# A two-layer graph transformer on eight cores: W loaded first, a small copy on ScalarE, part of a softmax's scaling on GpSimd, the last store on ScalarE's queue, and new instruction orders

## The chip, the cores and the metric

The kernel runs on all 8 cores of one Trainium2 chip. Each core takes 8 of the 64 graphs and has all the weights; the cores exchange nothing. The metric is the device time in microseconds of the slowest core. The engines of a core are named as the profile names them: PE (TensorE), ACT (ScalarE), DVE (VectorE), POOL (GpSimd), SP (SyncE, which here only issues DMAs). Each engine runs its instructions in the order in which they are written; a wait holds everything behind it on that engine.

## The reference

Every graph has 128 nodes with 256 features, and one adjacency matrix is shared by all. Cut to what matters:

```python
h = max(layernorm(x), 0)                        # first layer: a graph attention (GAT)
hw = h @ W;  s1, s2 = hw @ a1, hw @ a2
e = leaky_relu(s1[:, None] + s2[None, :], 0.2) * adj
att = softmax(e, axis=-1)                       # the scaling of p0 is this softmax's division
x1 = x + elu(att @ hw + beta * hw)
h = max(layernorm(x1), 0)                       # second layer: 8 heads of 32
q, k, v = split(h @ w_qkv)
p = softmax(where(adj == 0, -inf, q @ k.T / sqrt(32)))
o = (p @ v) @ w_proj + b_proj
out = x1 + o + layernorm(o) * gamma + beta2
```

## The kernel before, in words

A unit u (0 to 7) is one graph; two units make a group g (0 to 3). There are no loops over units: each engine's stream is written out by hand as a list of small steps, `step(u)` or `step(g)`, and each step waits on semaphores for what it needs and increments one when it is done. The tables at the top of the file (`turns(...)`) hold the place of each unit in the order in which a step is taken, because a semaphore is waited for by that count. PSUM has eight banks, and a table (`Z_BANK`, `HW_BANK`, ...) says which bank each product of each unit uses; a `wait_ge` written among PE's steps holds PE until an earlier owner of a bank has been read.

The steps of a unit, in the order of the data:

- x is loaded by SP's queue (units 0 and 1 alone, then groups 1 and 2, lines 271 and 274) and ACT's queue (group 3, line 687). ACT's queue also issues, first of all, the vector a (`a_sb`, line 683), then W (`wx`, 684), the adjacency, beta, x of group 3 and w_qkv.
- `layer_stats`, `layer_moments` (DVE, 919, 925) give the mean and the variance, `add_eps` and `inverse_std` (POOL, 1261, 1274) the reciprocal deviation. `centred` (DVE 931 or POOL 1279) subtracts the mean, `z_turn(0, u)` (PE, 354) transposes, `h_copy` (ACT, 706) applies the maximum with 0.
- `w_turn` (PE, 331) transposes W, `w_t_copy` (ACT, 700) copies the result out of PSUM, `a_turn` (PE, 322) and `a_copy` (DVE, 882) do the same with a, `w_times_a` (PE, 339) multiplies them, and `wa_copy` (DVE, 887) puts the two columns W a beside W, so that one product (`gat_product`, PE, 360) gives hw, s1 and s2 together. For units 0 and 1 the product without these columns goes ahead (`gat_product_without_sums`), and the two columns follow (`gat_sums`).
- `hw_copy` (ACT, 719), `s2_turn` (PE, 379), `leaky` (ACT, 723), `e0_masked` (DVE, 951: mask and row maximum), `negate_max_0` (DVE, 958), `p0_exp` (ACT, 729: exponential and row sum), `inverse_0` (DVE, 964), `p0_scale` (ACT, 735: p0 times the reciprocal sum), `p0_turn` (PE, 383), `p0_t_copy` (DVE, 969, which adds beta on the diagonal), `att0` (PE, 387), `h_exp` (ACT, 739), `elu_low`, `elu_high` (DVE, 975, 981), which gives x1.
- The second layer norm: `layer_stats(1, u)` and so on, `norm` (DVE 937 or POOL 1285), `z_turn(1, u)`, `h_high` (ACT, 712) and `h_low` (DVE, 944), which split h into two parts of lower precision; w_qkv is split likewise by `wq_high` (ACT, 692) and `wq_low` (DVE 900 or POOL 1249).
- Per group `q_product`, `k_product`, `v_product` (PE, 313, 12 matmuls of 256 columns each) and their copies out of PSUM (ACT 743 to 751 or DVE 986 to 994).
- Per unit `scores` (PE, 437), and by halves s of four heads `maxima` (DVE, 1004), `p_exp` (ACT, 761, four exponentials with row sums), `p_turn` (PE, 445), `p_t_copy` (ACT 769 or DVE 1012); then `inverse` (DVE, 1016), `inv_spread` (POOL 1296 or DVE 1020), `inv_turn` (PE, 473), `inv_copy` (ACT 773 or DVE 1024), `av` (PE, 462), `normalise` (DVE, 1032), `proj` (PE, 478 and 481).
- The last layer norm: `layer_stats(2, u)`, `layer_moments(2, u)`, `centre`, `residual` (DVE, 1037, 1044), `add_eps`, `inverse_std`, `scale_y`, `add_residual` (POOL, 1302, 1307; for unit 7 one DVE step, `result`, 1051), and `store` (SP, 294). `x1_beta` (POOL, 1291) prepares what `residual` adds.

`keep_warm(bank, n)` (PE, 487) issues n matmuls of 512 columns on a zeroed tile whose result nobody reads. All stores are on SP's queue, the last two in the order 7, 6.

Of the kernel before, what the change touches and what calls it, by code (L numbers as in the profile page):

```python
# [5 lines left out]
ALU = mybir.AluOpType  # L6
# [8 lines left out]
P = 128  # L15
# [6 lines left out]
def turns(*order):  # L22
# [16 lines left out]
POOL_RESULTS = turns(0, 1, 4, 3, 2, 5, 6)
DVE_RESULTS = turns(7)  # L40
INV_REP_POOL = turns(0, 1, 2, 4, 5, 6, 7)
INV_REP_DVE = turns(3)
GAT_PRODUCTS = turns(1, 0, 3, 2, 5, 4, 7, 6)
S2_TURNS = turns(1, 0, 3, 2, 5, 4, 7, 6)
P0_TURNS = turns(1, 0, 3, 2, 5, 4, 7, 6)
ATT0S = turns(1, 0, 3, 2, 4, 5, 7, 6)
Q_PRODUCTS = turns(0, 1, 2, 3)
K_PRODUCTS = turns(0, 1, 2, 3)
SCORES = turns(0, 1, 3, 2, 4, 5, 6, 7)
P_TURNS = turns((0, 0), (0, 1), (1, 0), (3, 0), (1, 1), (3, 1), (2, 0), (4, 1), (5, 0), (2, 1), (4, 0), (5, 1), (6, 0), (6, 1), (7, 1), (7, 0))  # L50
V_PRODUCTS = turns(1, 0, 2, 3)
INV_TURNS = turns(1, 3, 0, 2, 4, 6, 5, 7)
AVS = turns(0, 1, 3, 2, 4, 5, 6, 7)
PROJS = turns(0, 1, 4, 2, 3, 5, 6, 7)
HS = turns(0, 1, 3, 2, 4, 5, 7, 6)
HW_COPIES = turns(1, 0, 3, 2, 5, 4, 7, 6)
LEAKYS = turns(1, 0, 2, 3, 5, 4, 7, 6)
P0_EXPS = turns(1, 0, 2, 3, 5, 4, 6, 7)
P0_SCALES = turns(1, 0, 2, 3, 4, 5, 7, 6)
WQ_HIGHS = turns(0, 1, 2)  # L60
H_EXPS = turns(1, 0, 3, 2, 4, 5, 7, 6)
H_HIGHS = turns(1, 0, 2, 3, 4, 5, 6, 7)
P_EXPS = turns((0, 0), (0, 1), (1, 1), (1, 0), (3, 1), (3, 0), (2, 1), (2, 0), (4, 0), (4, 1), (5, 0), (5, 1), (6, 1), (6, 0), (7, 1), (7, 0))
MASKED_E0 = turns(1, 0, 2, 3, 5, 4, 7, 6)
MAXIMA_0 = {1: 1, 0: 2, 2: 3, 3: 3, 4: 4, 5: 4, 6: 5, 7: 5}
INVERSES_0 = {1: 1, 0: 2, 2: 3, 3: 3, 4: 4, 5: 4, 6: 5, 7: 5}
P0_T_COPIES = turns(1, 0, 3, 2, 5, 4, 7, 6)
ELU_LOWS = turns(1, 0, 3, 2, 4, 5, 7, 6)
X1S = turns(1, 0, 3, 2, 4, 5, 7, 6)
H_LOWS = turns(1, 0, 2, 3, 4, 5, 6, 7)  # L70
MAXIMA = turns((0, 0), (0, 1), (1, 1), (1, 0), (3, 1), (3, 0), (2, 1), (2, 0), (4, 0), (4, 1), (5, 0), (5, 1), (6, 1), (6, 0), (7, 1), (7, 0))
INVERSES = turns(0, 1, 3, 2, 4, 5, 6, 7)
NORMALISED = turns(0, 1, 3, 2, 4, 5, 6, 7)
CENTRES = turns(0, 1, 4, 2, 3, 5, 6, 7)
# [37 lines left out]

def gat_transformer(nc, x, adj, gat_w, gat_a, gat_beta, w_qkv, w_proj, b_proj, ln_gamma, ln_beta, out):
# [14 lines left out]
    with ExitStack() as ctx:  # L128
# [116 lines left out]
        p0_ready, p0_turned, p0_t_ready, att0_done = sem("p0_ready"), sem("p0_turned"), sem("p0_t_ready"), sem("att0_done")  # L245
# [22 lines left out]
        def _(sp):  # L268
# [38 lines left out]
        def _(pe):  # L307
# [1103 lines left out]
```

## Time and profile before

| what | value |
|---|---|
| runs of the kernel before | 86.12 and 91.51 us, median 88.81 |
| the profiled execution | 86.67 us |
| span of its slowest core (core 4) | 84.9 us |
| spans of the 8 cores | 81.6 to 84.9 us |
| busy on core 4: PE, DVE, ACT, POOL | 74.2, 65.2, 58.7, 41.5 us |

The span runs from the first to the last instruction of a core; the execution's own time has 1.77 us more around it. A start in a row is in us from the span's start. A matmul's duration in a row includes its way through the array; what the next one has to wait is the distance between starts.

### The profile page before, as it was taken

How to read it: one execution, taken by the hardware profiler on the slowest of the kernel's cores; microseconds unless marked ns; L12 is line 12 of the kernel's file. 1: busy time of each engine (PE TensorE's matmuls, PEld its weight loads, DVE VectorE, ACT ScalarE, POOL GpSimd, SP SyncE). 2: the span in 40 equal slices, each digit the busy share in tenths (PEclk: the TensorE clock that was granted, in tenths of full speed). 3: DMA queues.
4: the chain of work that ended last, by engine and by line, in shares of the span. 5: the costliest groups of instructions: out<-in, count | busy, mean ns of one | idle time of the engine just before them, and what ended most of it. 6: DMA issues, size and time to landing. Idle time of an engine off the chain costs nothing.

```text
span 84.9 us, 2109 instructions; the slowest of 8 cores (81.6 to 84.9 us)
## 1 busy us (share of the span) xinstructions
PE 74.2 (87%) x656; PEld 58.8 (69%) x656; DVE 65.2 (77%) x298; ACT 58.7 (69%) x223; POOL 41.5 (49%) x88
## 2 busy tenths in 40 slices
PE   4984999998997887899999999999999999999300
PEld 1323798865665874889898879888988788968100
DVE  3340325989999799999896877999999999755960
ACT  0330406799998654999999999799748799971000
POOL 5193009940375397028501009216276067998750
PEclk9999999999999999999999999999999999999985
DMA  1589714280000000000000000000101001011103
GB/s 31 176 226 274 238 75 120 40 88 4 8 4 0 0 0 0 0 0 0 8 0 0 8 0 8 0 0 4 62 0 49 20 0 66 8 62 62 62 0 124
DMA packets 3525, 3.87 MB, mean 46 GB/s; under 512 B 310, under 2 KB 3258, under 8 KB 3514
## 3 DMA queue, kind: packets, MB, share of 16 engines
q1 hardware_dynamic: 2548, 2.36, 10.7%
q10 hardware_dynamic: 966, 1.38, 5.4%
q8 instruction: 5, 0.08, 0.4%
q14 instruction: 6, 0.05, 0.2%
HBM read 2.69 MB, written 1.05 MB: 44 GB/s over the span
## 4 chain that ended last, share of the span: by engine, by line
PE 64%; ACT 9%; DVE 9%; DMA 7%; issue 3%; POOL 2%; ACTq 1%; DVEq 0%
PE bank L313 17%; PE bank L445 7%; DMA wx<-in_L_gnn_W_dram 7%; PE bank L481 7%; PE score L437 6%; PE bank L462 4%; PE bank L360 3%; PE bank L387 3%; ACT hw L719 3%; PE bank L354 2%; DVE e L951 2%; PE bank L478 2%; PE bank L473 2%; DVE z L937 2%; ACT p L729 2%
## 5 line engine op out<-in xcount | busy, mean ns | idle before, releaser
L761 ACT ACTIVATE p<-masked,neg_max 128x128 f32<-128x128 f32 x64 | 24.8, 393 | 0.4 <-DVE neg_max L1004 0.4
L1004 DVE CUSTOM_DVE_ANT_0 masked<-score,mask_add 128x128 f32<-128x128 f32 x64 | 14.3, 284 | 1.0 <-PE score L437 0.8
L761 ACT ACTIVATION_READ_ACCUMULATOR p<-masked,neg_max 128x1 f32 x64 | 12.3, 192 | 0.0
L1274 POOL TENSOR_TENSOR rstd<-var_eps,minus_half 128x1 f32<-128x1 f32 (+1 forms) x18 | 11.0, 611 | 1.4
L1291 POOL TENSOR_TENSOR xs<-x,lnb_m 128x512 f32<-128x512 f32 x4 | 5.1, 1287 | 8.7 <-DVE x L981 8.6
L313 PE MATMUL bank<-h_hi,wq_lo 128*128 128x256 f32 x28 | 8.4, 299 | 0.8 <-DVE h_lo L944 0.8
L360 PE MATMUL bank<-wx,h 128*128 128x258 f32 (+2 forms) x36 | 8.3, 366 | 0.0
L481 PE MATMUL bank<-wp,inv_t 128*128 128x256 f32 x32 | 8.1, 379 | 0.0
L445 PE MATMUL bank<-ident,p 128*128 128x128 f32 x52 | 7.8, 276 | 0.1
L313 PE MATMUL bank<-h_lo,wq_hi 128*128 128x256 f32 x28 | 7.8, 280 | 0.0
L313 PE MATMUL bank<-h_hi,wq_hi 128*128 128x256 f32 x28 | 7.8, 280 | 0.0
L919 DVE BATCH_NORM_STATS2 stats<-xs 128x6 f32<-128x256 f32 x8 | 3.2, 420 | 5.3 <-DMA xs<-in_x_dram 5.3
L487 PE MATMUL bank<-warm 128*128 128x512 bf16 x13 | 6.1, 592 | 1.2 <-DVE warm L1054 1.2
L1296 POOL COPY inv_rep<-inv_sum 128x256 f32<-128x256 f32 x7 | 2.8, 398 | 8.8 <-DVE inv_sum L1016 8.8
L1279 POOL TENSOR_SCALAR z<-xs,moments 128x256 f32<-128x256 f32 x3 | 3.6, 1199 | 7.2 <-DVE moments L925 7.2
L360 PEld LDWEIGHTS bank<-wx,h 128*128 128x128 f32 x36 | 6.4, 202 | 0.8 <-ACT h L706 0.2
L445 PEld LDWEIGHTS bank<-ident,p 128*128 128x128 f32 x52 | 5.8, 141 | 1.1 <-issue 0.5
L354 PE MATMUL bank<-ident,z 128*128 128x128 f32 x26 | 5.7, 305 | 1.0 <-DVE z L937 0.7
L1261 POOL TENSOR_TENSOR var_eps<-moments,eps 128x1 f32<-128x1 f32 (+1 forms) x18 | 3.7, 204 | 5.2 <-DVE moments L925 5.2
L313 PEld LDWEIGHTS bank<-h_hi,wq_lo 128*128 128x128 f32 x28 | 5.3, 189 | 1.3 <-issue 1.2
L481 PEld LDWEIGHTS bank<-wp,inv_t 128*128 128x128 f32 x32 | 5.5, 190 | 0.5
L437 PE MATMUL score<-k,q 32*128 32x128 f32 x128 | 5.8, 296 | 0.0
(141 smaller groups left out, 211.2 us busy)
## 6 DMA issues: line engine op xcount, KB each, us to landing
out_dram<-exp_h SPq DMA_DIRECT2D x8, 128.0 KB, 1.7
wq<-in_L_gnn_w_qkv_dram ACTq DMA_DIRECT2D x1, 768.0 KB, 9.5
xs<-in_x_dram SPq DMA_DIRECT2D x2, 256.0 KB, 7.3
xs<-in_x_dram SPq DMA_DIRECT2D x2, 128.0 KB, 3.2
wx<-in_L_gnn_W_dram ACTq DMA_DIRECT2D x1, 256.0 KB, 6.3
xs<-in_x_dram ACTq DMA_DIRECT2D x1, 256.0 KB, 8.0
wp<-in_L_gnn_w_proj_dram SPq DMA_DIRECT2D x1, 256.0 KB, 3.3
lnb<-in_L_gnn_ln_beta_dram SPq DMA_DIRECT2D x1, 128.0 KB, 4.4
```

What stands on the lines that cost most here:

```text
L313: mm = pe.matmul(dst, lhs(i, c), rhs(j, c), start=(n == 0), stop=(n == 3 * C - 1))
L354: mm = pe.transpose(bk[Z_BANK[k][u]][:, c * N:(c + 1) * N], z[u][:, c * P:(c + 1) * P], ident[:, :])
L360: mm = pe.matmul(bk[HW_BANK[u]][:, first:last], h[g][:, c, b * N:(b + 1) * N], wx[:, c, first:last], start=(c == 0), stop=(c == C - 1))
L437: mm = pe.matmul(bk[j][:, c * N:(c + 1) * N], q[g][rows, c, tok], k[g][rows, c, tok], start=True, stop=True)
L445: mm = pe.transpose(dst[:, i, :], p[u % NP][:, s * HC + i, :], ident[:, :])
L481: mm = pe.matmul(dst, o_t[u][:, c * N:(c + 1) * N], wp[:, c, :], start=False, stop=(c == C - 1))
L487: pe.matmul(bk[bank][:, :], warm[:, 0:P], warm[:, :], start=True, stop=True)
L761: ins = act.activation(p[u % NP][:, at, :], masked[u % 2][:, at, :], ACT.Exp, scale=-1.0, bias=neg_max[u][:, s, j, c:c + 1], accum_out=sum ...
L1004: ins = dve.tensor_tensor_reduce(masked[u % 2][:, s * HC + j * C + c, :], src[:, j, c, :], mask_add[:, :], 1.0, HIGHEST, ALU.add, ALU.min, ...
L1261: pool.tensor_tensor(var_eps[k][g][:, cols], moments[k][g][:, cols, 1], eps[:, cols], ALU.add).then_inc(eps_added[k], 1)
L1274: pool.tensor_tensor(rstd[k][g][:, cols], var_eps[k][g][:, cols], minus_half[:, cols], ALU.pow).then_inc(rstd_ready[k], 1)
L1291: pool.tensor_tensor(xs[g][:, :, :], x1[g][:, :, :], lnb_m1[:, :].unsqueeze(1).broadcast_to([P, PAIR, D]), ALU.add).then_inc(x1b_ready, 1)
```

## The change

In words: (1) ACT's queue issues W before a. (2) PE's stream opens with 8 warming matmuls in place of 5, then W's transposes; `z_turn(0, 0)` and `a_turn` come behind W; there are 16 warming matmuls as before, elsewhere. (3) `a_copy` and `wa_copy` go from DVE to ACT. (4) `p0_scale` of units 1, 5 and 7 goes from ACT to POOL, with a semaphore of its own. (5) Unit 7 is stored by ACT's queue, at the end of ACT's stream. (6) The shares move: `centred` on POOL for 2 units in place of 3, `norm` on POOL for 6 in place of 4, `wq_low` on POOL for two parts in place of one, `inv_spread` on POOL for 3 units in place of 7, `v_copy` on DVE for 2 groups in place of 1, `p_t_copy` on DVE for 5 halves in place of 6, `inv_copy` on DVE for 4 units in place of 2. (7) Every stream has a new order (units mostly 0, 1, 2, ... where they were 1, 0, 3, 2, ...), and the banks are dealt out anew. The computation is the same.

```diff
-WQ_LOW_POOL = turns(2)
-WQ_LOW_DVE = turns(0, 1)
+P0_POOL = turns(1, 5, 7)
+P0_ACT = turns(0, 2, 3, 4, 6)
+WQ_LOW_POOL = turns(0, 2)
+WQ_LOW_DVE = turns(1)
...
             def p0_turn(u):
-                pe.wait_ge(p0_ready, P0_SCALES[u])
+                if u in P0_POOL:
+                    pe.wait_ge(p0_pool, P0_POOL[u])
+                else:
+                    pe.wait_ge(p0_act, P0_ACT[u])
...
             pe.wait_ge(warm_ready, 1)
-            keep_warm(7, 5)
+            keep_warm(7, 8)
+            w_turn()
+            pe.wait_ge(pool_const, 1)
+            keep_warm(5, 1)
+            z_turn(0, 0)
+            keep_warm(6, 1)
             a_turn()
-            pe.wait_ge(pool_const, 1)
-            keep_warm(6, 3)
-            z_turn(0, 0)
-            keep_warm(5, 1)
-            w_turn()
-            pe.wait_ge(h_ready, HS[0])
-            keep_warm(6, 2)
+            keep_warm(4, 2)
             z_turn(0, 1)
+            w_times_a()
             gat_product_without_sums(0)
-            w_times_a()
+            pe.wait_ge(wa_ready, 1)
+            keep_warm(6, 1)
             gat_product_without_sums(1)
             pe.wait_ge(wa_ready, 1)
+            gat_sums(0)
             gat_sums(1)
-            gat_sums(0)
...
+            p_turn(7, 0)
+            pe.wait_ge(inv_t_act, INV_T_ACT[6])
             p_turn(7, 1)
-            pe.wait_ge(p_t_act, P_T_ACT[6, 0])
-            inv_turn(5)
-            v_product(3)
-            pe.wait_ge(o_t_ready, NORMALISED[5])
-            proj(5)
-            p_turn(7, 0)
-            av(6)
+            pe.wait_ge(o_t_ready, NORMALISED[6])
+            proj(6)
+            pe.wait_ge(p_t_act, P_T_ACT[7, 1])
             inv_turn(7)
             av(7)
-            pe.wait_ge(o_t_ready, NORMALISED[6])
-            proj(6)
             pe.wait_ge(o_t_ready, NORMALISED[7])
             proj(7)
...
+            act.dma_start(wx[:, :, 0:D], gat_w.rearrange("(c p) f -> p c f", p=P)).then_inc(w_loaded, 16)
             act.dma_start(a_sb[:, :], gat_a.rearrange("(i d) a -> i (d a)", i=2)).then_inc(a_loaded, 16)
-            act.dma_start(wx[:, :, 0:D], gat_w.rearrange("(c p) f -> p c f", p=P)).then_inc(w_loaded, 16)
...
+            def a_copy():
+                act.wait_ge(a_turned, 1)
+                act.activation(a_t[:, :, :], bk[WA_BANK][:, 0:2 * C].rearrange("p (c i) -> p c i", i=2), ACT.Copy).then_inc(a_t_ready, 1)
...
+            def store(u):
...
+                act.dma_start(out[u, :, :], y[u][:, :]).then_inc(out_stored, 16)
+
+            w_t_copy()
+            a_copy()
             h_copy(0)
-            w_t_copy()
             h_copy(1)
+            wa_copy()
+            hw_copy(0)
             hw_copy(1)
-            hw_copy(0)
...
             inv_copy(7)
+            store(7)
...
+            def p0_scale(u):
+                g, b = of(u)
+                pool.wait_ge(inv0_ready, INVERSES_0[u])
+                pool.tensor_scalar(p0[u][:, :], p0[u][:, :], inv_sum0[g][:, b:b + 1], 1.0, ALU.mult, ALU.mult).then_inc(p0_pool, 1)
...
             scale_y(6)
+            add_residual(6)
             add_eps(2, 7)
             inverse_std(2, 7)
-            add_residual(6)
```

The orders of the stretch that the prediction walks through, as the changed streams have them: PE up to `p_turn(0, 0)` takes both `gat_sums`, then the first layer with the units in the order 0, 1, 3, 2, 4, 5, 7, 6, then q(0), `att0(5)`, k(0), v(0), `scores(0)`, `att0(7)`, `att0(6)`, k(1), q(1), v(1), `scores(1)`, q(2), `p_turn(0, 1)`, `p_turn(0, 0)`. ACT takes k(1), q(1), `h_high(5)`, `h_high(4)` and only then its first `p_exp`. DVE takes `mask` just ahead of the first `maxima`. POOL takes `centred(7)` and behind it `p0_scale(1)`; `p0_scale(5)`, `wq_low(0)`, `wq_low(2)` one behind the other; and `x1_beta(1)`, `x1_beta(3)` behind `norm(4)`.

## Rows read from the trace of the kernel before

**Rows 1.** Spans and granted clock of all cores, two of them.
```profile
core 0: 81.6 us, clock 0.989
core 4: 84.9 us, clock 0.985
```

**Rows 2.** The chain that ended last, core 4: start, us, what.
```profile
0.72 0.55 ACTq L683
1.31 6.30 DMA wx<-in_L_gnn_W_dram
```

**Rows 3.** Windows, core 4: length, busy of PE, PEld, DVE, ACT, POOL, clock, DMA.
```profile
34.00:78.00 44.00, 43.75 (x492) 37.67 (x492) 39.30 (x206) 39.04 (x165) 20.71 (x42) 1.00 0.05 17
```

**Rows 4.** Core 0: W's transposes (min/median/max ns, starts) and the first hw copies.
```profile
L331 PE MATMUL bank<-ident,wx x4: 272/273/273, 5.9 to 6.2; 128*128 128x128 f32 x4
...
10.13 0.92 ACT L719 ACTIVATE hw<-bank,rstd 128x258 f32<-128x258 f32 x2 [2.58 <-PE bank L360]
```

**Rows 5.** The same two of core 4.
```profile
L331 PE MATMUL bank<-ident,wx x4: 421/421/475, 7.7 to 8.4; 128*128 128x128 f32 x4
...
13.38 0.92 ACT L719 ACTIVATE hw<-bank,rstd 128x258 f32<-128x258 f32 x2 [2.91 <-PE bank L360]
```

**Rows 6.** DMA, core 4, 0 to 3 us, ACT's queue: packets, MB, share.
```profile
q10 hardware_dynamic: 4, 0.00, 0.2%
```

**Rows 7.** Timeline of PE, core 4: start, us, line, what, count.
```profile
8.57 1.06 PE L487 MATMUL bank<-warm 128*128 128x512 bf16 x2
9.42 0.64 PE L354 MATMUL bank<-ident,z 128*128 128x128 f32 x2
9.85 1.40 PE L360 MATMUL bank<-wx,h 128*128 128x256 f32 x4
11.09 0.95 PE L339 MATMUL bank<-a_t,w_t 128*128 128x2 f32 x8
```

**Rows 8.** Groups by line and form, core 4: busy, mean ns, idle before.
```profile
L735 ACT ACTIVATE p<-p,inv_sum 128x128 f32<-128x128 f32 x8 | 2.9, 393 | 0.0
L1279 POOL TENSOR_SCALAR z<-xs,moments 128x256 f32<-128x256 f32 x3 | 3.6, 1199 | 7.2 <-DVE moments L925 7.2
L1285 POOL TENSOR_SCALAR z<-x,neg_mean,rstd 128x256 f32<-128x256 f32 x4 | 2.2, 556 | 0.4 <-POOL neg_mean L1267 0.2
```

**Rows 9.** Timeline of POOL and DVE, core 4, around 31 us.
```profile
30.35 1.92 DVE L937 TENSOR_SCALAR z<-x,neg_mean,rstd 128x256 f32<-128x256 f32 x2
...
30.84 2.55 POOL L1291 TENSOR_TENSOR xs<-x,lnb_m 128x512 f32<-128x512 f32 x2
```

**Rows 10.** The chain again, pieces on PE near 42 us.
```profile
41.25 0.66 PE score L437 x16
...
42.27 0.43 PE bank L387 x2
...
42.82 2.84 PE bank L313 x24
```

**Rows 11.** Timeline of ACT, core 4: the first exponential, and what follows four.
```profile
35.28 0.40 ACT L761 ACTIVATE p<-masked,neg_max 128x128 f32<-128x128 f32 x1
...
36.84 0.58 ACT L743 ACTIVATE q<-bank 128x512 f32<-128x512 f32 x1
```

**Rows 12.** The chain, core 4, unit 6's last statistics.
```profile
78.26 0.45 DVE stats L919
...
79.26 0.56 POOL rstd L1274
```

**Rows 13.** Timeline, core 4, the end: last product, last steps of POOL and DVE.
```profile
78.18 1.03 PE L481 MATMUL bank<-wp,inv_t 128*128 128x256 f32 x4
...
81.25 0.72 POOL L1307 TENSOR_TENSOR exp_h<-exp_h,z 128x256 f32<-128x256 f32 x1
81.31 0.94 DVE L1051 SCALAR_TENSOR_TENSOR exp_h<-exp_h,rstd,z 128x256 f32<-128x256 f32 x1 [0.28 <-POOL rstd L1274]
```

**Rows 14.** Timeline of SP, core 4: the last two stores.
```profile
82.28 0.81 SPq L294 DMA_DIRECT2D out_dram<-exp_h  x2
```

More of the change, by code:

```diff
@@ L547, in _ @@
             q_product(0)
+            pe.wait_ge(leaky_ready, LEAKYS[7])
+            att0(5)
             s2_turn(6)
-            p0_turn(5)
-            p0_turn(4)
             wait_wq(1)
+            pe.wait_ge(exp_ready, H_EXPS[4])
+            pe.wait_ge(x1_ready, X1S[4])
             k_product(0)
-            pe.wait_ge(q_act, Q_ACT[0])
-            z_turn(1, 3)
-            z_turn(1, 2)
-            att0(4)
+            wait_wq(2)
+            pe.wait_ge(leaky_ready, LEAKYS[6])
+            v_product(0)
@@ L620, in _ @@
-            pe.wait_ge(o_t_ready, NORMALISED[1])
-            z_turn(1, 7)
+            pe.wait_ge(v_dve, V_DVE[1])
+            p_turn(0, 1)
+            p_turn(0, 0)
+            z_turn(1, 7)
+            wait_qk(1)
+            pe.wait_ge(max_ready, MAXIMA[1, 1])
+            scores(2)
+            pe.wait_ge(p_t_act, P_T_ACT[0, 1])
+            k_product(2)
+            pe.wait_ge(p_t_dve, P_T_DVE[0, 0])
+            inv_turn(0)
+            p_turn(1, 0)
+            pe.wait_ge(max_ready, MAXIMA[2, 0])
@@ new lines, in _ @@
+            scores(3)
+            pe.wait_ge(inv_t_dve, INV_T_DVE[0])
+            p_turn(1, 1)
+            pe.wait_ge(k_act, K_ACT[2])
+            z_turn(1, 6)
+            pe.wait_ge(p_t_dve, P_T_DVE[1, 0])
+            av(0)
+            v_product(2)
+            wait_qk(2)
+            pe.wait_ge(max_ready, MAXIMA[3, 1])
+            scores(5)
+            pe.wait_ge(h_hi_ready, H_HIGHS[6])
+            pe.wait_ge(h_lo_ready, H_LOWS[6])
+            p_turn(2, 0)
+            wait_h1(3)
+            q_product(3)
@@ L622, in _ @@
+            pe.wait_ge(p_t_dve, P_T_DVE[2, 0])
+            k_product(3)
+            pe.wait_ge(max_ready, MAXIMA[5, 0])
+            scores(4)
+            pe.wait_ge(q_dve, Q_DVE[3])
+            p_turn(3, 1)
+            pe.wait_ge(v_act, V_ACT[2])
+            inv_turn(1)
             pe.wait_ge(pool_const, 2)
@@ L640, in _ @@
[L640 to L656 removed]
+            pe.wait_ge(p_t_act, P_T_ACT[3, 1])
@@ L657, in _ @@
+            proj(2)
+            pe.wait_ge(p_t_act, P_T_ACT[5, 0])
+            inv_turn(4)
+            av(3)
+            p_turn(5, 1)
+            wait_qk(3)
+            pe.wait_ge(y_ready, CENTRES[1])
+            scores(6)
+            pe.wait_ge(y_ready, CENTRES[2])
+            p_turn(4, 1)
+            pe.wait_ge(o_t_ready, NORMALISED[3])
+            proj(3)
+            pe.wait_ge(p_t_act, P_T_ACT[4, 1])
+            inv_turn(5)
+            av(4)
             pe.wait_ge(max_ready, MAXIMA[6, 0])
@@ L833, in _ @@
[L833 to L853 removed]
+            p0_scale(6)
@@ L854, in _ @@
+            v_copy(0)
+            h_high(3)
+            h_high(2)
+            h_exp(7)
+            h_exp(6)
+            k_copy(1)
+            q_copy(1)
+            h_high(5)
+            h_high(4)
+            p_exp(0, 1)
+            p_exp(0, 0)
+            q_copy(2)
+            p_t_copy(0, 1)
+            p_exp(1, 0)
+            h_high(7)
+            p_exp(1, 1)
+            k_copy(2)
             p_exp(2, 0)
             h_high(6)
-            h_high(7)
-            p_t_copy(2, 0)
+            p_exp(3, 1)
@@ L1057, in _ @@
             layer_stats(0, 0)
-            a_copy()
             layer_moments(0, 0)
+            centred(0)
             layer_stats(0, 1)
@@ L1155, in _ @@
+            layer_moments(1, 6, 7)
+            h_low(5)
+            h_low(4)
+            v_copy(1)
+            maxima(1, 0)
+            maxima(1, 1)
+            inverse(0)
+            p_t_copy(0, 0)
             maxima(2, 1)
             maxima(2, 0)
+            h_low(7)
+            inv_copy(0)
+            p_t_copy(1, 0)
+            maxima(3, 0)
+            maxima(3, 1)
+            normalise(0)
+            p_t_copy(1, 1)
+            h_low(6)
+            inverse(1)
+            inv_spread(1)
@@ L1348, in _ @@
             norm(6)
+            norm(7)
+            x1_beta(0)
+            inv_spread(0)
+            x1_beta(2)
             inv_spread(2)
```

714 lines of the change are left out of this document (318 added, 396 removed).

## The prediction

> **What bounds the kernel now.** I read the cores first [rows 1]: the metric is the slowest, core 4, with a span of 84.9 us; core 0 needs 81.6. The profiled execution took 86.67, 1.77 more than its span; it lies 2.14 below the median of the two runs shown (88.81) and 0.55 above the lower one. The sum is made against 86.67.
>
> Second, the chain of waits [rows 2]. It opens with W's load, issued at 1.31 behind a's issue of 0.55, landed at 7.61. Third, the windows [rows 3]: from 34 to 78 us PE is busy 43.75 of 44 us, DVE 39.30, ACT 39.04. So in the second layer PE sets the pace, the other two are one tenth behind, and POOL has room. Fourth, the start of cores 0 and 4 side by side [rows 4, 5]: W's transposes start at 5.9 and last 272 ns each on core 0, at 7.7 and 421 ns on core 4; the first hw copy starts at 10.13 and 13.38. That is 3.25 apart, and the spans are 3.3 apart: what the slowest core loses before its first hw copy comes out at the end, one for one. Last, the end [rows 13, 14]: the last product ends at 79.21, DVE's result at 82.25, the stores are issued till 83.09.
>
> **The change part by part.**
>
> W first. W's issue moves from 1.31 to 0.72, so it lands up to 0.59 sooner. Nothing of ACT's queue moves in the first 3 us [rows 6], while the first units of x do, so W may gain less: between 0 and 0.59. I take 0.5, near the upper end, since the whole issue moves: 7.1. The Trainium skill, "DMA: Bandwidth & Descriptors", section "Queues, rings and completion order", says that each DMA engine takes turns between the queues' rings; W would then share with x's first units, and by that W would gain about half, 0.3, and the time would be 0.2 more than below. a's load is late by 0.4, which its later use hides.
>
> PE's opening. Until now a and z(0, 0) were turned before W landed; now they stand behind W. From W's landing: its transposes 0.9 (7.7 to 8.57, [rows 5, 7]), four warming matmuls at 0.43 (two took 0.85, [rows 7]) 1.7, z(0, 0) 0.43, a 0.4 (an estimate: half of W's transposes); less 0.2, as the last warming matmul should run at the higher rate: z(0, 1) starts at 7.1 + 3.2 = 10.3. In the kernel before it was 3.96 from there to the first hw copy (9.42 to 13.38). Now one warming matmul is added (0.2), and the turn and the first product, which ran slowly (0.43 and 1.24, [rows 7]), run at the higher rate (0.6 less): 3.56. The first hw copy starts at 13.9, 0.5 later than before. Bounds: if PE reaches the higher rate with W, 1.5 less; if W gains nothing, 0.5 more. PE idles from 4.6 (eight matmuls from 1.2 on) to W's landing, where it was kept busy before. Core 0 had the higher rate at W and core 4 not, so I count the slowest core as slow. The Trainium skill, "TensorE: Matmul & The Clock Gate", section "What's actually happening", holds that the engine is throttled by default and that activity releases it; that speaks against this edit, since it takes activity away ahead of W. By it core 0 too would be slow here, which does not move the slowest core.
>
> The copies of a and W a on ACT. Bounds are ACT's other forms: 0 (ACT idles before its first hw copy for 2.91, [rows 5]) and 0.39 each [rows 8]. ACT has nothing else to do there; PE waits for W a only behind the product of unit 0 (0.86), which covers it. I take 0. If that cover is gone, 0.3 each.
>
> Scaling of p0 on POOL. ACT loses three steps of 393 ns [rows 8]. On POOL the nearest rows are 256 columns with two pointers, 556 ns, and with a pointer and a constant, 1199 ns [rows 8]; for 128 columns that bounds it by 0.28 and 1.2. I take 0.6, half of the row with the same kinds of operands. `p0_scale(1)` stands behind `centred(7)` (1.2), so `p0_turn(1)` waits until about 19.3, and behind it on PE `gat_product(4)` and `att0(1)`; ACT would have had it by 18.9. Cost 0.4, in the walk below.
>
> The new orders. I followed the four queues from 13.9 on, each step starting when its predecessor lets go and what it waits for is there. PE waits about 0.4 at 19, 0.7 at 22.5 (hw of unit 5), 0.3 at 23.3 (x1 of unit 1). `q_product(0)` starts at 28.4, when POOL has done `wq_low(0)`. `scores(0)` starts at 33.2, the first `p_exp` at 39.8 (35.28 now, [rows 11]), and `p_turn(0, 0)` ends at 43.5.
>
> There I count what PE has left. Before, at 43.5 it was 0.7 into `v_product(0)` [rows 10]: left were 0.72 of it, `q_product(2)` (1.42) and `att0(6)` (0.43) that the new order has behind it, while the new order still owes `scores(3)` or one like it (0.66); all else is equal on both sides. PE is ahead by 0.72 + 1.42 + 0.43 - 0.66 = 1.9. Before, PE's last product ended at 79.21. ACT however is not ahead: it owes 14 halves of exponentials at 1.56 (35.28 to 36.84, [rows 11]), 21.8, and 8.4 of copies, so it can't end before 73.6. DVE owes some 32 and can't end before 75.4. All three are near each other, so in-order waits will cost more than now; I give 0.4 back. PE ends 1.5 earlier.
>
> POOL holds DVE. Two norms on DVE took 1.92 while POOL added two tiles of 512 columns (2.55, [rows 9]); by 0.35 each they need 0.7, so each such add can hold DVE by 0.6 to 1.27. There is one more of these (`wq_low(0)`), and `x1_beta(1)` and `(3)` fall on 37 to 39.7, where DVE prepares the first exponentials. Bounds 0 and 2.5; I take 0.5, an estimate between them and near the lower: most of DVE's steps there read PSUM, as the two norms did not.
>
> The end. Statistics to reciprocal deviation took unit 6 1.56 (78.26 to 79.82, [rows 12]); the last result took 0.94 beside POOL's add [rows 13], and 0.43 is what such a step takes alone. Now the add stands ahead of `add_eps(2, 7)` and unit 6 is 2 us ahead, so no add lies beside it: from the last product 0.1 + 1.56 + 0.1 + 0.43 = 2.2 in place of 3.04 (79.21 to 82.25). Gain 0.85, say 0.9; bounds 0.4 (the add still beside it) and 1.0.
>
> The last store. Two issues in a row took 0.81 [rows 14]; now the last stands alone on ACT, behind which nothing waits. Gain 0.4; bounds 0 and 0.8.
>
> Sum: -1.5 + 0.5 - 0.9 - 0.4 = -2.3, that is 84.4.
>
> **The rivals.** (A) ACT becomes the bound, slower. For it: the first exponential starts 4.5 later, and ACT then owes 33.8 (all 16 halves, 25.0, and 8.8 of copies); before, it needed about 41.6 for 37.0 of work from its first exponential on, 4.6 of it waits. With these waits it ends at 39.8 + 33.8 + 4.6 = 78.2, 1.3 later than now, which the end's 1.3 pays back: 86.7. If POOL's two adds hold DVE at 37 to 39.7 by their whole 2.5, the first exponential starts at 42.3 and the time is 89.2. It turns slower by 2% from a first exponential at 41.5. Against it: those 4.6 are waits for PE, which is ahead. (B) No change: the 1.9 that PE is ahead goes in waits of engines that are all full, or the slow start costs 1 more. For it: DVE and ACT are within a tenth of PE [rows 3]. 86.67 - 0.4 (only the store is left) = 86.3. (C) The opening does better: PE has the higher rate at W, as on core 0 [rows 4]. 1.5 less, 82.9; with W at its earliest and no hold, 82.2. Against it: PE is idle just ahead. The Trainium skill's clock gate section, named above, goes against C. (D) W does not land earlier, its last packets being late anyway: 84.9.
>
> **How the numbers follow.** A measurement of this kernel can tell about 2%, 1.7 us: faster is below 84.9, slower above 88.4. Forecast and D, 0.48 (83.4 to 85.7; a quarter of it above 84.9); C 0.17; B and A's even form 0.20; A's slower form 0.15. Faster: 0.36 + 0.17 + 0.02 = 0.55; same 0.30; slower 0.15. The range for 8 in 10 runs from C's lower end, 82.0, to 88.0, between B and A; the likeliest case's own range is 83.4 to 85.7.
>
> **What would show it.** On the slowest core: W's transposes at 7.1 and 421 ns each, the first hw copy near 13.9; `p0_turn(1)` waiting for POOL; POOL's scaling at 0.6; first `q_product` near 28.4, first exponential near 39.8; PE full from 34 to 77; the last result 0.43 long, 2.2 behind the last product; the store on ACT's queue beside SP's. I am wrong if the first hw copy is 1 us off either way, if ACT or DVE is full while PE waits in 45 to 75, or if the first exponential starts after 41.5.

## The result, and the profile of the changed kernel

The changed kernel takes 82.29 us (median of 11 runs, 81.99 to 82.56), the kernel before 86.18 beside it (10 runs, 85.59 to 92.16). Three of those ten took 91 to 92 us in a second, slower state, and the ratio leaves them out: 0.958, 95% interval 0.955 to 0.960, faster by 4.2%. The forecast was 84.4, with 82.0 to 88.0 around it: the sign is right, the size is not. The profiled execution took 82.25, its slowest core's span is 80.5, so 1.75 lies around it (1.77 before) and the two executions differ by 4.4 (86.67 to 82.25).

The cores first (span, mean granted clock), beside [rows 1]: where the cores lay up to 3.3 apart, they now lie 0.8 apart.

```profile
core 1: 79.7 us, clock 0.982
core 2: 80.5 us, clock 0.985
...
core 4: 80.4 us, clock 0.985
```

The chain of the slowest core, core 2, beside [rows 2] (start, us, what). No DMA stands at its head any more: it opens with the eight warming matmuls, and W's turn follows them with no gap.

```profile
1.18 3.59 PE bank L490 x8
4.77 0.85 PE bank L331 x4
6.91 0.54 PE bank L490 x2
7.67 0.79 PE bank L339 x8
```

W's own row (the DMA issues in the first 8 us, core 2; the last number is the us from issue to landing) and the bytes of ScalarE's queue up to 3 us, which had moved nothing by then on core 4 [rows 6]:

```profile
wx<-in_L_gnn_W_dram ACTq DMA_DIRECT2D x1, 256.0 KB, 3.1
...
q10 hardware_dynamic: 186, 0.19, 20.9%
```

W is issued at 0.74 and lands 2.9 to 4.3 later on the eight cores, at 3.6 to 5.0; before it was issued at 1.31 and took 4.2 to 6.3, so it landed at 5.5 to 7.6. The prediction's bound for this was 0 to 0.59 sooner; the latest of the eight cores has it 2.6 sooner (7.6 to 5.0). On core 2 it is there at 3.8, and PE is still at its warming matmuls until 4.8.

W's transposes and the first hw copy on core 2, beside [rows 4, 5] (the first row: shortest, median and longest in ns, first and last start). The transposes last 417 ns, as on the slow core before, but they start at 4.6, not 7.7, and the hw copy comes at 10.88, not 13.38 (forecast 13.9):

```profile
L331 PE MATMUL bank<-ident,wx x4: 417/417/417, 4.6 to 5.2; 128*128 128x128 f32 x4
...
10.88 0.92 ACT L737 ACTIVATE hw<-bank,rstd 128x258 f32<-128x258 f32 x2 [2.21 <-PE bank L360]
```

The window from 34 to 78 us, beside [rows 3]: PE 40.79 busy of 44 (it ends 2 us before the window does), DVE 39.99, ACT 35.89, POOL 23.63.

```profile
34.00:78.00 44.00, 40.79 (x465) 33.92 (x463) 39.99 (x204) 35.89 (x153) 23.63 (x42) 1.00 0.07 23
```

What holds PE in the second layer. First the timeline of core 2 around 34 and 38 us, in the order POOL, DVE, PE, as it answers to [rows 9]:

```profile
34.03 2.54 POOL L1307 TENSOR_TENSOR xs<-x,lnb_m 128x512 f32<-128x512 f32 x2
...
34.27 1.13 DVE L905 TENSOR_SCALAR mask_add<-adj_sb 128x128 f32<-128x128 f32 x1
...
38.53 0.38 PE L313 MATMUL bank<-h_hi,wq_lo 128*128 128x256 f32 x1 [0.53 <-DVE h_lo L958]
```

And the chain in that stretch:

```profile
34.36 1.06 DVE mask_add L905
...
37.84 0.65 DVE h_lo L958 x2
```

The mask's step, 0.22 long in the kernel before, where it stood early, lasts 1.13 here because POOL's addition of 512 columns runs beside it. Behind it DVE owes the first eight maxima and a unit's statistics, and only then the low parts of units 4 and 5, for which PE waits 0.53. The Trainium skill, "SBUF — State Buffer", section "SBUF: two separate sides", says that VectorE and GpSimd share one pair of ports as a lock held for a whole instruction. The trace agrees: the mask ends 0.1 after the first addition does, while the maxima, one of whose inputs lies in PSUM, keep their 0.29 beside the second.

The end of core 2, beside [rows 13, 14], in the order PE, POOL, DVE, ACT's queue:

```profile
74.95 1.02 PE L484 MATMUL bank<-wp,inv_t 128*128 128x256 f32 x4
...
75.94 0.72 POOL L1328 TENSOR_TENSOR exp_h<-exp_h,z 128x256 f32<-128x256 f32 x1
...
77.61 0.48 DVE L1065 SCALAR_TENSOR_TENSOR exp_h<-exp_h,rstd,z 128x256 f32<-128x256 f32 x1
...
78.12 0.37 ACTq L798 DMA_DIRECT2D out_dram<-exp_h  x1
```

The last product ends at 75.97 and the last result at 78.09: 2.1 in place of 3.04, as forecast (2.2). The addition of unit 6 now ends ahead of it.

**One cut that sorts everything.** Take each core's first hw copy. What lies behind it, to the end of the span, is nearly the same on all eight cores of a kernel: 71.4 to 71.5 us before, 69.4 to 69.7 after. So the 4.4 are two parts that can be read apart: 2.5 ahead of the first hw copy of the slowest core (13.38 to 10.88) and 1.9 behind it (84.9 - 13.38 = 71.5 to 80.5 - 10.88 = 69.6). The forecast had 0.5 lost ahead of it and 2.8 gained behind.

### The profile page after: what moved, and what is told of

Same layout as the page of the kernel before. It is cut to its first block, busy times and chain, and to the rows that moved or that the text cites. A ratio compares the mean times of both kernels' runs of the same rounds, so it can differ in the third digit from the quotient of the medians.

```text
span 80.5 us, 2113 instructions; the slowest of 8 cores (79.7 to 80.5 us)
## 1 busy us (share of the span) xinstructions
PE 72.9 (91%) x656; PEld 58.6 (73%) x656; DVE 64.6 (80%) x300; ACT 58.0 (72%) x220; POOL 42.7 (53%) x89
## 4 chain that ended last, share of the span: by engine, by line
PE 67%; DVE 24%; issue 4%; POOLq 1%; ACT 0%; POOL 0%; DVEq 0%
PE bank L313 15%; PE bank L448 8%; PE bank L360 8%; PE bank L490 7%; DVE masked L1018 6%; PE score L440 5%; PE bank L484 4%; PE bank L354 4%; PE bank L390 3%; PE bank L465 3%; DVE stats L933 2%; DVE x L989 2%; DVE x L995 2%; PE bank L476 1%; DVE z L1058 1%
## 5 line engine op out<-in xcount | busy, mean ns | idle before, releaser
L1290 POOL TENSOR_TENSOR rstd<-var_eps,minus_half 128x1 f32<-128x1 f32 (+1 forms) x18 | 11.2, 622 | 1.2
L313 PE MATMUL bank<-h_hi,wq_lo 128*128 128x256 f32 x32 | 9.5, 298 | 0.5 <-DVE h_lo L958 0.5
L448 PE MATMUL bank<-ident,p 128*128 128x128 f32 x64 | 9.4, 280 | 0.0
L313 PE MATMUL bank<-h_lo,wq_hi 128*128 128x256 f32 x32 | 9.0, 280 | 0.0
L313 PE MATMUL bank<-h_hi,wq_hi 128*128 128x256 f32 x32 | 9.0, 280 | 0.0
L448 PEld LDWEIGHTS bank<-ident,p 128*128 128x128 f32 x64 | 6.9, 141 | 1.6 <-issue 0.6
L787 ACT ACTIVATE p_t<-bank 128x512 f32<-128x512 f32 x11 | 6.3, 592 | 2.0 <-PE bank L448 2.0
L484 PE MATMUL bank<-wp,inv_t 128*128 128x256 f32 x28 | 7.2, 378 | 0.0
L1312 POOL COPY inv_rep<-inv_sum 128x256 f32<-128x256 f32 x3 | 1.2, 396 | 9.3 <-DVE inv_sum L1030 9.3
L313 PEld LDWEIGHTS bank<-h_lo,wq_hi 128*128 128x128 f32 x32 | 6.0, 188 | 0.0
L313 PEld LDWEIGHTS bank<-h_hi,wq_hi 128*128 128x128 f32 x32 | 6.0, 188 | 0.0
```

Source lines behind the costliest of these rows:

```text
L313: mm = pe.matmul(dst, lhs(i, c), rhs(j, c), start=(n == 0), stop=(n == 3 * C - 1))
L448: mm = pe.transpose(dst[:, i, :], p[u % NP][:, s * HC + i, :], ident[:, :])
L484: mm = pe.matmul(dst, o_t[u][:, c * N:(c + 1) * N], wp[:, c, :], start=False, stop=(c == C - 1))
L787: act.activation(p_t[u % NP][:, s * HC:(s + 1) * HC, :], heads(bk[PT_BANK[u, s]])[:, :, :], ACT.Copy).then_inc(p_t_act, 1)
L1290: pool.tensor_tensor(rstd[k][g][:, cols], var_eps[k][g][:, cols], minus_half[:, cols], ALU.pow).then_inc(rstd_ready[k], 1)
```

## The experiments

The table has, for each run's profiled execution, W's landing and the first hw copy (earliest to latest core), and the stretch behind it. Ratios are to the kernel before, with the interval.

| run | W lands | first hw copy | behind it | ratio |
|---|---|---|---|---|
| before | 5.5 to 7.6 | 10.1 to 13.4 | 71.4 to 71.5 | 1 |
| changed | 3.6 to 5.0 | 10.3 to 10.9 | 69.4 to 69.7 | 0.958 (0.955 to 0.960) |
| w_first | 3.9 to 5.2 | 11.9 to 13.3 | 71.4 to 71.9 | 1.008 (1.001 to 1.015) |
| a_first | 5.1 to 7.4 | 11.3 to 17.5 | 69.3 to 69.5 | 1.020 (0.996 to 1.045) |
| w_late | 4.5 to 6.2 | 10.7 to 16.3 | 69.4 to 69.5 | 1.014 (0.997 to 1.032) |
| warm_more | 4.5 to 6.2 | 11.2 to 12.1 | 69.4 to 69.7 | 0.963 (0.959 to 0.966) |
| warm_few | 3.7 to 4.8 | 11.2 to 14.7 | 69.4 to 69.5 | 0.999 (0.989 to 1.010) |
| opening_only | 3.6 to 5.4 | 10.3 to 13.0 | 71.4 to 71.8 | 0.976 (0.972 to 0.980) |
| p0_act | 3.6 to 5.2 | 10.0 to 11.2 | 71.2 to 71.9 | 0.982 (0.977 to 0.986) |
| add_late | 3.9 to 5.6 | 10.2 to 11.4 | 69.9 to 70.7 | 0.969 (0.965 to 0.973) |
| store_sp | 3.9 to 5.1 | 10.0 to 11.4 | 69.3 to 70.3 | 0.962 (0.959 to 0.965) |
| mask_early | 3.7 to 4.9 | 9.9 to 11.2 | 69.0 to 69.2 | 0.948 (0.941 to 0.956) |
| mask_again | 3.8 to 4.7 | 10.0 to 11.1 | 68.9 to 69.3 | 0.949 (0.945 to 0.953) |
| mask_beta | 3.7 to 5.2 | 9.8 to 11.2 | 69.4 to 70.4 | 0.960 (0.956 to 0.963) |
| mask_ten | 3.8 to 5.2 | 10.1 to 11.7 | 68.9 to 69.3 | 0.953 (0.948 to 0.957) |

### The start

**w_first**, W's issue alone moved in the kernel before:

```diff
+            act.dma_start(wx[:, :, 0:D], ...).then_inc(w_loaded, 16)
             act.dma_start(a_sb[:, :], ...).then_inc(a_loaded, 16)
-            act.dma_start(wx[:, :, 0:D], ...).then_inc(w_loaded, 16)
```

> The kernel before with the issues of W and of a exchanged on ScalarE's queue, and nothing else. Theory T (W that is issued first lands about 2.5 us sooner on the slow cores, not the 0 to 0.59 of the prediction, and the start passes it on): W lands on every core by 5.1, the latest first hw copy is at 11 instead of 13.4, the spread of the cores' spans falls from 3.3 to about 1 us, and the ratio is about 0.975. Rival R (W lands no sooner than 0.6; the new order of TensorE's opening brought the first hw copy forward): the latest W lands at 7.0, the latest first hw copy is at 12.8 or later, the ratio is 0.99 or more. Here a, which TensorE turns ahead of W, comes 0.5 later; under both theories that costs less than 0.2.

W landed as early as theory T said (by 5.2), and nothing came of it: T missed the time; R had the time and the latest hw copy right (13.3), but by a late W. The timeline of PE on the slowest core, core 6, has the reason:

```profile
1.18 2.31 PE L487 MATMUL bank<-warm 128*128 128x512 bf16 x5 [1.18 <-DVE warm L1054]
4.77 0.37 PE L322 MATMUL bank<-ident,a_sb 2*128 2x2 f32 x2 [1.28 <-DMA a_sb<-in_L_gnn_a_dram]
...
7.64 1.06 PE L331 MATMUL bank<-ident,wx 128*128 128x128 f32 x4
```

In PE's old order a and z(0, 0) are turned ahead of W. With W first, a lands later (PE turned it at 3.4 before, at 3.7 to 4.9 here), PE idles 1.28 for it, and W, long there, is turned at 7.64. The idle time only changed its owner, and on all eight cores W's four transposes now take the long duration (1.02 to 1.06 us; 0.60 to 0.66 on four of them before).

**a_first**, the changed kernel with the two issues in the old order:

```diff
+            act.dma_start(a_sb[:, :], ...).then_inc(a_loaded, 16)
             act.dma_start(wx[:, :, 0:D], ...).then_inc(w_loaded, 16)
-            act.dma_start(a_sb[:, :], ...).then_inc(a_loaded, 16)
```

> The changed kernel with a's load issued ahead of W's again, and nothing else. Theory T: the latest W lands at 6.5 to 7.6, the latest first hw copy is 1.5 to 2.5 later than in the changed kernel, at 12.4 to 13.4, the cores' spans spread by 2 us or more again, and the ratio is 0.98 to 0.985, where the changed kernel has 0.958. Rival R: the first hw copy stays by 11.5 and the ratio is 0.96 to 0.965.

**w_late**, W first, issued later (at 1.15):

```diff
+            act.wait_ge(warm_ready, 1)
             act.dma_start(wx[:, :, 0:D], ...).then_inc(w_loaded, 16)
```

> The changed kernel with W still first in ScalarE's queue, but behind a wait for VectorE's first memset, so that its issue starts near 1.3 as in the kernel before, with nothing ahead of it in the queue. Two forms of theory T part here. T1 (the time of the issue decides: W's packets get in ahead of the later units of x or they don't): W lands at 5.5 to 7.6 as in the kernel before, the ratio is 0.98 to 0.985. T2 (what holds W up is a's transfer of two rows ahead of it in the same queue): W lands 0.6 later than in the changed kernel, at 4.2 to 5.6, and the ratio is 0.963 to 0.967.

W landed in a_first as theory T had it (the latest at 7.4) and in w_late between T1 and T2. The times of both came out worse than any theory had them, no faster than the kernel before, and by single cores: in w_late seven cores span 80.1 to 82.6 and core 5 85.8. Two cores of w_late side by side, first core 5, then core 2 (PE's timeline), show it. On both the warming matmuls end at 4.77, and W's turn comes 1.4 to 1.5 later.

```profile
6.19 1.11 PE L331 MATMUL bank<-ident,wx 128*128 128x128 f32 x4 [1.42 <-DMA wx<-in_L_gnn_W_dram]
...
10.07 1.71 PE L339 MATMUL bank<-a_t,w_t 128*128 128x2 f32 x8
11.64 2.05 PE L360 MATMUL bank<-wx,h 128*128 128x256 f32 x4
...
6.24 0.66 PE L331 MATMUL bank<-ident,wx 128*128 128x128 f32 x4 [1.47 <-DMA wx<-in_L_gnn_W_dram]
...
8.35 0.95 PE L339 MATMUL bank<-a_t,w_t 128*128 128x2 f32 x8
9.16 1.11 PE L360 MATMUL bank<-wx,h 128*128 128x256 f32 x4
```

The same products take 1.71 and 2.05 on core 5, 0.95 and 1.11 on core 2; core 5 stays at the long durations until its matmuls at 17. So a second theory, G: what costs is the idle stretch ahead of W, since on some cores the matmuls behind it stay long for many us. The number of warming matmuls is the same in these runs as in the changed kernel, so that is not it. The next two runs take landing and idle stretch apart.

**warm_few**, W early, PE idle ahead of it:

```diff
-            keep_warm(7, 8)
+            keep_warm(7, 4)
             w_turn()
```

> The changed kernel with four warming matmuls in place of eight ahead of W's turn: W lands as early, but TensorE has nothing from about 3 to W's landing. Theory G (an idle stretch ahead of W leaves the matmuls at the long duration for some us on some cores, and the slowest core pays for it): on some cores products that take 0.95 us for eight in the changed kernel take 1.7 here, the latest first hw copy is at 12 to 16, the spread of spans 2 or more, ratio 0.98 to 1.02. Rival (only W's landing counts): latest first hw copy at 10.9 or before, ratio 0.955 to 0.963.

**warm_more**, W late, PE busy until it is there:

```diff
+            act.wait_ge(warm_ready, 1)
             act.dma_start(wx[:, :, 0:D], ...).then_inc(w_loaded, 16)
...
-            keep_warm(7, 8)
+            keep_warm(7, 12)
```

> The changed kernel with W's issue at about 1.3 (behind the wait for VectorE's first memset, as in the run of that name) and twelve warming matmuls in place of eight, which keep TensorE busy until about 6.3. Theory G: with no idle stretch the long durations end as early as in the changed kernel, the latest first hw copy is 1.6 to 2 later than there, at 12.0 to 12.8, and no core stands out; ratio 0.975 to 0.982 (1.014 with eight). Rival (the late landing itself makes the slow cores): some core's first hw copy at 14 or later again, ratio above 0.995.

G held in both, and in warm_more the time is better than its own range (0.963, where it had 0.975 to 0.982). warm_few has W as early as the changed kernel and loses all of its gain (85.8 to 88.9 us); core 2 (PE's timeline, then a window: length, PE busy, granted clock, DMA share, GB/s):

```profile
1.18 1.89 PE L490 MATMUL bank<-warm 128*128 128x512 bf16 x4 [1.18 <-DVE warm L1068]
4.67 1.12 PE L331 MATMUL bank<-ident,wx 128*128 128x128 f32 x4 [1.60 <-DMA wx<-in_L_gnn_W_dram]
...
8.55 1.71 PE L339 MATMUL bank<-a_t,w_t 128*128 128x2 f32 x8
...
8.00:12.00 4.00, 4.00 (x16) 1.00 0.70 219
```

warm_more has W as late as w_late and keeps the gain but for 0.5%; core 5:

```profile
1.18 5.25 PE L490 MATMUL bank<-warm 128*128 128x512 bf16 x12 [1.18 <-DVE warm L1069]
6.27 0.60 PE L331 MATMUL bank<-ident,wx 128*128 128x128 f32 x4
...
8.32 0.95 PE L339 MATMUL bank<-a_t,w_t 128*128 128x2 f32 x8
```

w_late and warm_more differ by four matmuls whose result nobody reads, and by 5% of the time.

**opening_only**, the kernel before with W first in both places, and all later orders left alone:

```diff
+            keep_warm(7, 8)
+            w_turn()
             pe.wait_ge(pool_const, 1)
-            keep_warm(6, 3)
+            keep_warm(6, 1)
             z_turn(0, 0)
-            keep_warm(5, 1)
-            w_turn()
+            keep_warm(7, 1)
+            a_turn()
```

(W's issue, `w_t_copy` and `a_copy` move with it; `keep_warm(7, 5)` and `a_turn()` at the head go.)

> The kernel before with W issued first and TensorE's opening in the changed kernel's order (eight warming matmuls, W's turn, z(0, 0), and only then a); the copies of a and W a stay on VectorE, a's behind the second unit's centring; all later orders are those of before. From the first hw copy to the last result's start the kernel before took 67.9 on every core. Theory O (the start is worth all of its 2.5, once W is first both in the queue and on TensorE): latest first hw copy at 10.7 to 11.2, latest last result at 78.6 to 79.1, ratio 0.97 to 0.975. Rival (the start's gain needs the later orders too, or is given back): first hw copy at 12 or later, or more than 68.5 from it to the last result; ratio 0.985 or more.

Theory O by the time, just above its range: 2.4%, with the stretch behind the hw copy as before (71.4 to 71.8). The opening alone is over half of the gain. The profiled execution, at 86.35 us, is not one that the 2.4% stands on (the other four took 84.2 to 84.7), and its latest hw copy misses O's range: core 6, whose W came last, at 5.4 and so behind the warming matmuls, had it at 13.0, the others at 10.3 to 11.1.

**x_pairs_late**, the kernel before with two of the transfers that W shares with held back until W is there; only W's landing is read from it, since the late x makes the rest longer:

```diff
+            sp.wait_ge(w_loaded, 16)
             load_x_pair(1)
```

> The kernel before, with the loads of units 2 to 5 of x on SyncE's queue held until W has landed; a look at W's landing alone, since the late x makes the rest of the time longer by itself. If W's late landing in the kernel before comes from sharing the DMA engines with these 512 KB, W lands at 3.5 to 4.8 here although it is issued at 1.31. If it comes from somewhere else (a ahead of it, units 0 and 1), it still lands at 5.5 to 7.6 on some cores.

W took 3.1 to 5.5 from its issue: shorter on average (4.3 over the eight cores, 5.1 before), but not on the worst. Neither reading fits all cores. Over 16 cores each, from issue to landing it is 5.1 behind a at 1.31 (before and a_first), 4.3 first at 1.15 (w_late and warm_more), 3.75 first at 0.74 (changed and w_first). These averages put the earlier issue, a's transfer (with 0.16 of issue) and x's pairs at 0.6 to 0.8 each, but the cores of one execution lie up to 2.4 apart, so what makes W late stays open beyond that.

### Behind the first hw copy

**p0_act**, all scalings of p0 back on ACT:

```diff
-P0_POOL = turns(1, 5, 7)
+P0_POOL = {}
...
             h_exp(0)
+            p0_scale(1)
             leaky(2)
```

> The changed kernel with all eight scalings of p0 on ScalarE. The prediction had GpSimd's share cost 0.4 by a wait of TensorE for unit 1, and save three steps of 0.39 on ScalarE. Theory S (ScalarE is not the bound ahead of the first p_exp; moving them is worth little): from the first hw copy to the first p_exp 25.5 to 25.8, the ratio 0.956 to 0.962. Rival (ScalarE's 1.2 are on the path): first p_exp 0.5 to 1.2 later, ratio 0.965 to 0.972.

The rival, and by more than it said: the stretch behind the hw copy is 1.8 longer, all of it ahead of the first p_exp (27.5 from the hw copy on core 2, 25.6 in the changed kernel). PE's waits from 11 to 29 us, core 2 (who waited for whom, us in total, times, longest):

```profile
PE bank L386 <- ACT p L753: 1.5, 2, 0.8
```

These 1.5 were not there in the changed kernel, where POOL needed 0.37 a step. Part of the price is this run's own: ACT waits 0.7 for a reciprocal sum at the place where unit 1's step was put.

**add_late**, unit 6's addition behind unit 7's reciprocal deviation:

```diff
-            add_residual(6)
             add_eps(2, 7)
             inverse_std(2, 7)
+            add_residual(6)
```

> The changed kernel with GpSimd's addition for unit 6 put behind the reciprocal deviation of unit 7, as the kernel before has it, so that it lies beside VectorE's last result. Prediction's step: the last result takes 0.94 in place of 0.48, and store 6 comes later; 0.45 longer, ratio 0.961 to 0.966. Rival (unit 6 is early enough that the addition, wherever it stands, is done before the last result): 0.48, ratio 0.956 to 0.960.

The last result takes 0.92 beside the addition (timeline of core 1, DVE and POOL), and the stretch behind the hw copy is 0.5 longer on most cores. The ratio, 0.969, is 0.003 above the range expected. The profiled execution also has its latest hw copy at 11.4 in place of 10.9; whether the others do is not shown.

```profile
78.23 0.92 DVE L1065 SCALAR_TENSOR_TENSOR exp_h<-exp_h,rstd,z 128x256 f32<-128x256 f32 x1
...
78.15 0.72 POOL L1328 TENSOR_TENSOR exp_h<-exp_h,z 128x256 f32<-128x256 f32 x1
```

**store_sp**, the last store on SP's queue:

```diff
             store(6)
+            store(7)
             sp.wait_ge(out_stored, 16 * B)
```

> The changed kernel with the last store behind the seventh on SyncE's queue. Prediction's term: 0.4 (0 to 0.8) longer at the end. In the changed kernel the last result ends 2.4 before the span's end; with the term it is 2.65 to 3.2 and the ratio 0.961 to 0.967. Rival (the seventh store has been issued long before, so the queue is free): 2.4, ratio 0.956 to 0.960.

Inconclusive by the ratio, which touches the changed kernel's, and the rival's by the profile: from the last result's end to the span's end it is 2.1 to 2.3 on the eight cores, no longer than the 2.2 to 2.4 of the changed kernel. With unit 6 stored ahead of unit 7, SP's queue is free by then; I count the move of the queue as worth nothing that shows.

**mask_early**, then **mask_again** (the same kernel, run again), **mask_beta** and **mask_ten**:

```diff
             layer_stats(0, 3)
+            mask()
             layer_moments(0, 2, 3)
...
             elu_high(6)
-            mask()
```

> The changed kernel with the mask's step on VectorE put back to where the kernel before has it, behind the statistics of unit 3. In the changed kernel it takes 1.13 beside GpSimd's two additions and stands right ahead of the first maxima. Theory H (GpSimd's hold is on the path by that step): first p_exp 0.9 earlier after the first hw copy (24.7 in place of 25.6), and the last result up to 0.9 earlier; ratio 0.947 to 0.953. Rival (the stretch behind is set by TensorE or ScalarE): first p_exp earlier, last result within 0.2; ratio 0.956 to 0.960.

> The changed kernel with the mask put back early, the same kernel as in the run mask_early, over more rounds. There TensorE's wait of 0.5 for the low parts of unit 5 (behind the mask and the first maxima on VectorE's queue) was gone and the ratio 0.948, with an interval that touches the changed kernel's. Theory H (that wait was on the path): ratio 0.949 to 0.955, and from the first hw copy to the last result's start 66.2 to 66.4 on most cores. Rival (a chance of that chip): ratio 0.956 to 0.960, with 66.7.

The time fell as theory H said, by another way than it said. The first p_exp did not move (25.8 behind the hw copy): ACT has the high parts of units 5 and 4 ahead of it in its queue. What went is PE's wait for the low parts. All of PE's waits from 34 to 76 us, core 4 of mask_again, where the changed kernel has a second row of 0.5, for `h_lo`:

```profile
PE bank L481 <- DVE inv_t L1046: 0.5, 1, 0.5
```

mask_again took 82.01 us (81.84 to 82.25), 0.3 less than the changed kernel. Its ratio of 0.949 makes more of it than that, because the kernel before took about 0.5 us longer beside it than beside the changed kernel; the stretch behind the hw copy, 0.4 to 0.5 shorter in both runs, is the firmer number.

mask_beta moves POOL's two additions as well:

```diff
-            x1_beta(1)
-            x1_beta(3)
             negate_mean(6, 7)
...
             norm(7)
+            x1_beta(1)
+            x1_beta(3)
             x1_beta(0)
```

> The mask put back early, as in the run before, and besides GpSimd's additions for groups 1 and 3 moved behind the norms of units 6 and 7, so that nothing of GpSimd lies beside the first maxima. Theory H2 (the rest of GpSimd's hold is on the path too): the norms of 6 and 7 come 2 us sooner, the stretch from the first hw copy to the last result's start falls from 66.3 (mask alone) to 65.8 or less; ratio 0.940 to 0.945. Rival (behind the mask the first p_exp waits for ScalarE's queue, and the additions only hold VectorE elsewhere): 66.1 to 66.8, ratio 0.948 to 0.956.

It gives the gain back (69.4 to 69.7 on seven cores). POOL's additions have to go somewhere: four in a row later stand ahead of `inv_spread(0)`, for whose result PE now waits 0.3 to 0.4 on every core (core 0):

```profile
PE bank L476 <- POOL inv_rep L1312: 0.4, 1, 0.4
```

> As mask_again, with ten warming matmuls ahead of W's turn in place of eight, so that TensorE is busy until about 5.4 and no core's W lands behind them. Theory G2 (on the slowest core some 0.3 to 0.8 is still lost by W's landing behind the eighth matmul): latest first hw copy 0.3 sooner, at 10.7 to 10.9, ratio 0.944 to 0.950. Rival (the two matmuls cost the cores whose W is there what they give to the others): latest first hw copy 11.0 to 11.5, ratio 0.950 to 0.958.

The rival: behind the hw copy nothing changes, the latest hw copy is at 11.7, and the ratio is no better than with eight. Ten warming matmuls last until 5.4 and make the cores wait whose W is there.

## Why the prediction was wrong in its size

**W's landing: the step that failed.** The prediction let W gain "between 0 and 0.59", by the shift of its issue. The latest core gained 2.6, from 7.6 to 5.0. By the averages above, the earlier issue is one part of it and a's transfer ahead in the queue another; the rest, and why the latest core gains the most, is not shown. [rows 6] had a sign of it that was read too weakly: ScalarE's queue had moved nothing by 3 us while x was moving. The 0.3 that the prediction worked out for turns between the queues was too small as well. With this the start's term had the wrong sign: +0.5 forecast, -2.5 measured, the larger part of the gain. That the whole came out faster as forecast owes nothing to that step.

**PE's rate behind the idle stretch.** "PE idles from 4.6 to W's landing", and then, "the last warming matmul should run at the higher rate", as should the first product. The idle stretch did not come about, since W landed by 5.0 (PE idles for it at most 0.4, on three cores). Where it does come about, the higher rate does not follow on every core: in a_first, which is the start that the prediction described, the slowest core had its hw copy at 17.5, not 13.9, with products at the long duration throughout. The two errors have opposite signs. Had W landed when the prediction said, the change would have brought nothing (a_first, 1.020 with an interval that holds 1). None of the rivals was this case. C had the right time (82.2 to 82.9; its terms add up to 82.3) by another cause, the higher rate at W, which core 2 did not have; D ("its last packets being late anyway") is excluded by W's row.

The Trainium skill, "TensorE: Matmul & The Clock Gate", section "What's actually happening", which the prediction weighed against the change, holds that activity is what releases the throttle. warm_few and warm_more agree with it (1.71 and 0.95 us for the same eight products). It speaks for this edit, because W comes before the activity ends.

**The copies of a and W a on ACT: 0.** They last 0.17 each, and PE does not wait for them. Right.

**Scaling of p0 on POOL: 0.6 a step, 0.4 lost to a wait.** A step took 0.37, PE waited 0.2 in all, and undoing it costs 1.8. The price was within its bounds; the worth on ACT was missed: the sum has no term for it. In p0_act the chain runs over ACT from 18.6 to 23.4 us.

**The new orders and POOL's hold: 2.0 and -0.5 behind the hw copy (1.5 together).** From the hw copy to the last product's end it is 65.83 before and 65.09 after, so 0.74. The walk itself was good up to the first p_exp (25.9 behind the hw copy, 25.6 measured). From there to the last product's end it had 37.9 (39.8 to 77.7, the 0.4 given back included), and 39.5 were needed. 0.5 of these 1.6 is the mask beside POOL's addition, shown by mask_again: the prediction named those two additions, and gave their hold 0.5 as a term of its own. PE has one more wait there, 0.5 for unit 7's normalised output ahead of its last product, which mask_again keeps. Windows of the same form as [rows 3] account for the whole: first from the hw copy to the last product's end, before (core 4) and changed (core 2), then core 2 from the first p_exp on.

```profile
13.38:79.21 65.83, 63.33 (x615) 52.34 (x614) 58.13 (x275) 56.01 (x219) 33.83 (x65) 1.00 0.09 20
...
10.88:75.97 65.09, 63.14 (x613) 52.28 (x612) 57.99 (x279) 55.13 (x214) 37.15 (x68) 1.00 0.11 24
...
36.47:75.97 39.50, 38.31 (x443) 31.45 (x442) 35.74 (x188) 34.27 (x150) 19.76 (x39) 1.00 0.07 22
```

From the first p_exp on PE idles 1.19 (39.50 less 38.31), where 0.4 was allowed for, and is busy 38.31, where the forecast left 37.5: 0.8 of the 1.6 is waits, 0.8 is work that the walk and its count, "PE is ahead by 0.72 + 1.42 + 0.43 - 0.66 = 1.9", had left out. The first two rows show why that count could not hold. PE's busy time is the same within 0.2, so what there was to win was its idle time, 2.5 us. The walk itself kept 1.4 of waits (0.4, 0.7, 0.3) and gave 0.4 more back, which leaves 0.7 to win, not 2.0. The idle time fell to 1.95.

**The end: 0.9.** 0.92 measured (3.04 to 2.12), though the result step alone takes 0.48, not 0.43; add_late shows half of the gain by itself. **The last store: 0.4.** From the last result's end to the span's end it is 2.65 before and 2.41 after; store_sp gives none of it to the queue.

The sum by measured terms: start -2.5, orders and hold -0.74, end -0.92, behind the last result -0.24: -4.4, where the forecast had +0.5, -1.5, -0.9 and -0.4.

## What to carry to other kernels

When cores of one program differ, find the first event after which they run alike: here all that differed was over by the first hw copy, and each run could be split there into two numbers that do not mix. A load that PE waits for at the start is worth two things, its own time and the idle stretch that it makes; fill most of the stretch (four matmuls were too few here, eight enough, and ten brought nothing more), and see that the load is also first in the order of the engine that uses it (w_first gained nothing). Before counting how far an engine gets ahead, add up its idle time in that stretch: unless its own work shrinks it can win no more than that (2.5 here). When a cheap step is moved, ask what runs beside it in its new place: 0.22 became 1.13 here.

## What the runs showed of the hardware

- After an idle stretch of 0.8 to 2.6 us ahead of W the same matmuls last nearly twice as long on some cores (eight products 1.71 in place of 0.95), on the slowest for some 10 us of unbroken work, and on others not at all. The granted clock's column reads 1.00, the upper of the two levels, in both cases: in this stretch the durations tell the rate, and the column does not.
- An issue 0.57 us earlier, with nothing ahead in its queue, brought 256 KB in 1.9 to 2.6 us sooner (earliest and latest core).
- A GpSimd addition of two tiles in SBUF (1.27 us) held a VectorE step from SBUF to SBUF (0.22 alone, 1.13 beside it) until its end, and let steps that read PSUM pass.
